# Second layer's attention in an four-layer language-model kernel: POOL masks by position, gate logits in PSUM banks of their own, diagonal blocks stored by token, token-order gathers written out

## The chip, the cores and the metric

One core of a Trainium2 chip runs the whole program in one launch. Its engines are TensorE (PE, with its weight loads as PEld), VectorE (DVE), ScalarE (ACT), GpSimd (POOL) and SyncE (SP), which issues most transfers; POOL issues the indirect ones. Each runs its own queue of instructions and they meet at semaphores. The metric is the device time of one execution in microseconds, as the median of several runs.

## The reference, cut to what matters

Four layers work on 16 sequences of 128 tokens with 128 channels. Each has an attention of its own kind and a feed-forward with experts. The change touches the attention of the second layer, a linear attention whose state is corrected at every token, and the end of all four expert layers, where each token fetches what its experts made.

```python
# second layer's attention: 8 heads of 32, S is a 32 x 32 state per head
def step(S, inp):
    q_t, k_t, v_t, w_t, beta_t, g_t = inp
    Sw = jnp.einsum('bhdm,bhm->bhd', S, w_t)
    S = S - beta_t[:, :, None, None] * jnp.einsum('bhd,bhm->bhdm', Sw, w_t)
    S = S + jnp.einsum('bhd,bhm->bhdm', k_t, v_t)
    res = jnp.einsum('bhgd,bhdm->bhgm', q_t.reshape(B, HKV, G, D) * scale, S)
    return (S, (res * jnp.exp(g_t.reshape(B, HKV, G))[..., None]).reshape(B, H, D))
# beta = 2 sigmoid(x Wbeta' + bbeta), g = log_sigmoid(x Wg' + bg), w normalised per head

# an expert layer's end (two experts per token in the second layer; one or six in others)
gathered = o[jnp.minimum(dest, N * C - 1)]
y_flat = jax.ops.segment_sum(gathered * w[:, None], token, num_segments=BT)
```

The kernel does the 128 steps of a sequence at once. With the products beta w w' of a sequence's tokens as a strictly lower triangular matrix, the steps become a triangular system. Its 32 x 32 diagonal blocks are inverted first, then the system is solved block by block, and the products of keys, values and queries are masked to earlier tokens (or earlier and own).

## The kernel before

Each part is a `Block`, in which every engine has a queue written by hand; a barrier stands at a block's end. A sequence is a tile of 128 tokens on the partitions, and `B` = 16 tiles pass through each block. The change touches these blocks:

- **`combine_block`** (L1079, one per expert layer): POOL fetches rows of the experts' output `o_dram` in token order, one indirect transfer (gather) per tile and pick (L1109), into two halves `u` of a buffer `og`. A loop with a run-time index runs over pairs of halves. Ahead of each half POOL waits until DVE has released it (`used`), copies the half's row numbers from `dest` to the small tile `at` at an address computed from the index (L1105), waits for its own copy (L1107), and then issues the half's gathers: four in the first three layers, six in the last. DVE adds each gather to `h` (L1134, L1138). In all there are 160 gathers in 32 halves: 4, 8, 4 and 16 per layer.
- **`householder_projections`** (L1264): per tile, PE transposes the normalised input into PSUM tile `p_t` (L1321), multiplies it with the weights of keys and values (L1331), of w and queries (L1334), and of beta and gate (L1335); this last product goes into columns 128 to 143 of the same `p_t`. ACT copies the transpose (L1307) and keys and values (L1314). DVE copies w and queries (L1295), adds the bias to beta and gate (L1296), and sums POOL's squares (L1284, L1290). Before the transpose of the tile after next, which overwrites the `p_t`, PE waits until DVE's addition is done.
- **`diagonal_products`** (L1338): the products for the diagonal blocks, negated by DVE (L1389), are stored for every two tiles to `a1_diag_dram` (L1446), which is laid out by pair of tile and head, then token.
- **`invert_and_attend_ahead`** (L1451): SP loads the 128 pairs' diagonal blocks with a pair per partition into `low` (L1488). POOL fills `inv` with identities (L1497). DVE inverts all blocks at once, row by row, in 31 steps of one or two products (L1480) and as many sums (L1482), and SP stores the result (L1490). Meanwhile, per tile, PE transposes and forms products, ACT copies them from PSUM into `bm` and `am` (L1538), POOL multiplies `bm` by the strictly triangular mask `before` and `am` by `up_to` (L1503), each 128 partitions by 8 heads by 128 tokens, and PE applies them (L1593, L1600).
- **`solve_and_attend`** (L1615) follows and is not changed. It starts when the inverses are stored.

## Time and profile before

| | |
|---|---|
| runs | 1716.27, 1716.34 and 1716.84 us; median 1716.34 |
| profiled execution | 1716.89 us, its span 1714.8 us |
| busy share of the span | PE 56%, DVE 52%, PEld 44%, POOL 35%, ACT 28% |
| gathers in token order | 160 in four blocks, 1.26 us from one to the next within a half |
| projections of the second layer | PE from 358.8 us, its last matmul starts at 409.7 us |
| its inversion block | POOL's last mask starts at 549.9 us, DVE's last sum ends near 590.6 us |
| its solving block | from 597.4 us |

Times count from the start of the span. The span is what the profiler saw of the program on the core, and the execution's own time lies 2.1 us above it. An engine's busy share is an average over blocks in which different engines end last. In a timeline row the first number is the start, the second the duration, and the bracket behind gives how long the engine had been idle and what released it; a row with xN merges N neighbours. "issue" stands for time in which the engine waited for nothing that the profile shows.

### The profile page before, as it was taken

How to read it: one execution, taken by the hardware profiler on the slowest of the kernel's cores; microseconds unless marked ns; L12 is line 12 of the kernel's file. 1: busy time of each engine (PE TensorE's matmuls, PEld its weight loads, DVE VectorE, ACT ScalarE, POOL GpSimd, SP SyncE). 2: the span in 40 equal slices, each digit the busy share in tenths (PEclk: the TensorE clock that was granted, in tenths of full speed). 3: DMA queues.
4: the chain of work that ended last, by engine and by line, in shares of the span. 5: the costliest groups of instructions: out<-in, count | busy, mean ns of one | idle time of the engine just before them, and what ended most of it. 6: DMA issues, size and time to landing. Idle time of an engine off the chain costs nothing. (4 is left out here: it accounts for less than half of the span.)

```text
span 1714.8 us, 29501 instructions
## 1 busy us (share of the span) xinstructions
PE 965.4 (56%) x9380; PEld 753.9 (44%) x9381; DVE 888.8 (52%) x3037; ACT 477.4 (28%) x1486; POOL 596.0 (35%) x628
## 2 busy tenths in 40 slices
PE   0397737446775099996082043616622599995221
PEld 0265637424564088885051032505521377774110
DVE  3766254235499723333833455345569667674221
ACT  0222314223364022222031001311110278883000
POOL 3222205312498000000074500540001377774774
PEclk9998858778698555555577555657755699997555
DMA  5000001100300100002231201238006144442112
GB/s 166 0 0 1 0 25 54 39 22 13 89 3 2 55 11 14 14 11 75 98 91 51 60 13 51 72 113 267 0 26 110 36 135 129 134 129 79 47 47 58
DMA packets 142646, 100.61 MB, mean 59 GB/s; under 512 B 48960, under 2 KB 129728, under 8 KB 142144
## 3 DMA queue, kind: packets, MB, share of 16 engines
q1 hardware_dynamic: 126400, 66.08, 14.3%
q0 software_dynamic: 16128, 32.99, 7.0%
q8 instruction: 69, 1.13, 0.3%
q14 instruction: 49, 0.40, 0.1%
HBM read 72.82 MB, written 26.21 MB: 58 GB/s over the span
## 5 line engine op out<-in xcount | busy, mean ns | idle before, releaser
L2680 POOL DMA_INDIRECT L_ffn_x_xg<-L_ffn_xn_dram,L_ffn_who x160 | 153.0, 956 | 99.7 <-POOLq L2512 51.3
L1109 POOL DMA_INDIRECT L_ffn_c_og<-L_ffn_o_dram,L_ffn_c_at x160 | 153.5, 959 | 63.5 <-issue 37.5
L768 POOL IOTA L_ffn_sort_iota_e<- 128x8 f32 (+1 forms) x3 | 0.4, 145 | 371.2 <-POOLq L1863 269.9
L2703 PE MATMUL L_ffn_x_p_h<-L_ffn_wgu,L_ffn_x_xgt 128*128 x320 | 100.9, 439 | 0.0
L1480 DVE TENSOR_TENSOR a1i_terms<-a1i_inv,a1i_low 128x4 f32<-128x4 f32 (+30 forms) x46 | 83.2, 1834 | 12.5 <-DMA a1i_low<-a_diag_dram 11.4
L2807 DVE SCALAR_TENSOR_TENSOR L_ffn_x_hid<-L_ffn_x_sg,L_ffn_x_gate,L_ffn_x_p_h 128x128 f32<-128x128 f32 x160 | 55.6, 347 | 54.8 <-ACT L_ffn_x_sg L2760 53.5
L1138 DVE TENSOR_TENSOR h<-h,L_ffn_c_og 128x128 f32 x96 | 28.2, 294 | 93.3 <-DMA L_ffn_c_og<-L_ffn_o_dram,L_ffn_c_at 93.3
L991 POOL DMA_INDIRECT L_ffn_x_xg<-L_ffn_xn_dram,L_ffn_who x48 | 46.3, 965 | 58.6 <-issue 31.0
L1134 DVE SCALAR_TENSOR_TENSOR h<-L_ffn_c_og,L_ffn_gate,h 128x128 f32 x64 | 22.6, 354 | 82.4 <-DMA L_ffn_c_og<-L_ffn_o_dram,L_ffn_c_at 82.4
L1663 DVE TENSOR_TENSOR a1s_rr<-a1s_p_c,a_kv 32x128 f32<-32x128 f32 x96 | 27.0, 290 | 71.8 <-PE a1s_p_c L1751 67.3
L1710 ACT ACTIVATE a1s_uu<-a1s_p_c 32x128 f32<-32x128 f32 x128 | 32.8, 267 | 103.3 <-PE a1s_p_c L1768 102.9
L2703 PEld LDWEIGHTS L_ffn_x_p_h<-L_ffn_wgu,L_ffn_x_xgt 128*128 128x128 f32 x320 | 55.1, 192 | 13.3 <-issue 0.4
L2755 ACT ACTIVATE L_ffn_x_xgt<-L_ffn_x_p_t 128x128 f32<-128x128 f32 x160 | 32.1, 290 | 95.4 <-PE L_ffn_x_p_t L2696 95.3
L2760 ACT ACTIVATE L_ffn_x_sg<-L_ffn_x_p_h 128x160 f32<-128x160 f32 x160 | 48.5, 305 | 27.5 <-PE L_ffn_x_p_h L2703 27.3
L1938 POOL DMA_INDIRECT L_ffn_x_xg<-L_ffn_xn_dram,L_ffn_who x40 | 38.6, 965 | 44.5 <-POOLq L1936 32.6
L1768 PE MATMUL a1s_p_c<-a1s_rr,a1s_xs 32*32 32x32 f32 x768 | 49.8, 236 | 4.2 <-DVE a1s_rr L1663 3.5
L2775 ACT ACTIVATE L_ffn_x_wd1b<-L_ffn_wd 32x128 f32 x160 | 49.2, 308 | 8.1 <-PE L_ffn_x_p_t L2715 5.7
L1751 PE MATMUL a1s_p_c<-a1s_uu,a1s_lo 32*32 32x32 f32 (+2 forms) x768 | 50.5, 239 | 0.3
L1503 POOL TENSOR_TENSOR a1i_bm<-a1i_bm,before 128x1024 f32<-128x1024 f32 x16 | 50.2, 3138 | 1.3 <-ACT a1i_bm L1538 1.3
L1768 PEld LDWEIGHTS a1s_p_c<-a1s_rr,a1s_xs 32*32 32x32 f32 x768 | 44.4, 149 | 10.2 <-issue 7.8
L1751 PEld LDWEIGHTS a1s_p_c<-a1s_uu,a1s_lo 32*32 32x32 f32 (+2 forms) x768 | 44.6, 151 | 9.0 <-issue 6.8
L122 ACT ACT_TABLE_LOAD x6 | 7.7, 1283 | 139.9 <-PEq L64 103.4
(524 smaller groups left out, 2764.5 us busy)
## 6 DMA issues: line engine op xcount, KB each, us to landing
L_ffn_o_dram<-L_ffn_x_ob SPq DMA_DIRECT2D x104, 128.0 KB
L_ffn_wgu<-in_L_ffn_Wg SPq DMA_DIRECT2D x1, 5120.0 KB, 18.3
L_ffn_wgu<-in_L_ffn_Wu SPq DMA_DIRECT2D x1, 5120.0 KB, 32.4
L_ffn_xn_dram<-L_ffn_xn SPq DMA_DIRECT2D x4, 1024.0 KB, 5.7
L_ffn_wd<-in_L_ffn_Wd SPq DMA_DIRECT2D x4, 1024.0 KB, 13.9
L_ffn_x_xg<-L_ffn_xn_dram,L_ffn_who POOLq DMA_INDIRECT x248, 2.6
L_ffn_w2a<-in_L_ffn_W SPq DMA_DIRECT2D x5, 512.0 KB, 11.0
L_ffn_c_og<-L_ffn_o_dram,L_ffn_c_at POOLq DMA_INDIRECT x160, 2.5
```

The lines of the kernel that those rows point to most:

```text
L991: g.indirect_dma_start(out=xg[:, t % 2, u, :], out_offset=None, in_=xn_dram, in_offset=bass.IndirectOffsetOnAxis(ap=route.who[:, U * t + u ...
L1109: g.indirect_dma_start(out=og[:, u, r, :], out_offset=None, in_=o_dram, in_offset=bass.IndirectOffsetOnAxis(ap=at[:, u, r:r + 1], axis=0)) ...
L1480: return (nc.vector.tensor_tensor(out=terms[:, :, first:last, first:i], in0=inv[:, :, first:last, first:i], in1=low[:, :, i, first:i].unsq ...
L1503: return g.tensor_tensor(out=flat, in0=flat, in1=per_tile(triangle, NH), op=ALU.mult)
L1751: last = nc.tensor.matmul(p_c[block_of(c), r, 0, DH * j:DH * j + DH], lo[0:CK * c, b % 2, r, j, block_of(c)], uu[0:CK * c, b % 2, r, DH * ...
L1768: last = nc.tensor.matmul(p_c[t, r, 1, DH * j:DH * j + DH], xs[t, b % 2, PER * r + j], right, start=True, stop=True)
L1938: g.indirect_dma_start(out=xg[:, t % 2, u, :], out_offset=None, in_=xn_dram, in_offset=bass.IndirectOffsetOnAxis(ap=route.who[:, tile:tile ...
L2680: g.indirect_dma_start(out=xg[:, t % DEEP, u, :], out_offset=None, in_=xn_dram, in_offset=bass.IndirectOffsetOnAxis(ap=route.who[:, U * t ...
L2703: nc.tensor.matmul(p_h[u][:, 0:2 * H], xgt[:, t % 2, u, :], wgu[:, expert(pe, experts, t, u)].rearrange("c e n -> c (e n)"), start=True, s ...
L2760: nc.scalar.activation(sg[:, u, :], p_h[u][:, 0:H], ACT.Silu).then_inc(sg_ready[u], 1)
L2775: last = nc.scalar.activation(wd1b[part, t % 2], wd1[part, expert(act, experts, t, u)].rearrange("p e n -> p (e n)"), ACT.Copy)
L2807: nc.vector.scalar_tensor_tensor(out=hid[:, u], in0=sg[:, u, 0:T], scalar=gate[:, t % 2, u:u + 1], in1=p_h[u][:, H:H + T], op0=ALU.mult, o ...
```

## The change

Four edits are made together.

- The loop of POOL in `combine_block` is written out in Python. A gather reads its row numbers in place, from a column of `dest`; the tile `at`, its copies and semaphores go. POOL waits for the release of a half from its second use on.
- In the projections, beta and gate get PSUM tiles of their own, `p_g`. The transpose waits for ACT's copy `xt_ready` where it waited for `g_done`, and the second projection waits for `g_done` where it waited for `w_done`.
- `a1_diag_dram` is laid out by token, then pair: a store writes 2 KB in one piece per token, and the load picks 128 bytes per token and pair.
- POOL masks with `affine_select`, which keeps an element by its position (column against partition) and sets the others to 0, instead of multiplying by a mask tile.

```diff
-                with g.Fori(0, TURNS) as i:
+                for i in range(TURNS):
                     for u in range(2):
-                        g.wait_ge(used[u], i + 1)
-                        g.tensor_copy(at[:, u, :], dest_c[:, bass.ds((2 * i + u) * R, R)]).then_inc(at_ready[u], 1)
-                        g.wait_ge(at_ready[u], i + 1)
-                        g.nop(nofuse=True)
+                        if i:
+                            g.wait_ge(used[u], i)
                         for r in range(R):
+                            n = (2 * i + u) * R + r
                             g.indirect_dma_start(out=og[:, u, r, :], out_offset=None, in_=o_dram,
-                                                 in_offset=bass.IndirectOffsetOnAxis(ap=at[:, u, r:r + 1], axis=0)
+                                                 in_offset=bass.IndirectOffsetOnAxis(ap=dest_c[:, n:n + 1], axis=0)
...
-    diag_dram = nc.dram_tensor("a1_diag_dram", (PAIRS, T, CK), f32, kind="Internal").ap()
+    diag_dram = nc.dram_tensor("a1_diag_dram", (T, PAIRS, CK), f32, kind="Internal").ap()
...
+        p_g = [s.ps(f"a1p_p_g{u}", [T, 512]) for u in range(2)]
...
-                    nc.vector.tensor_tensor(bg[:, b, :], p_t[b % 2][:, G], bbg[:], ALU.add).then_inc(g_done, 1)
+                    nc.vector.tensor_tensor(bg[:, b, :], p_g[b % 2][:, 0:2 * NH], bbg[:], ALU.add).then_inc(g_done, 1)
...
                     if b >= 2:
-                        pe.wait_ge(g_done, b - 1)
+                        pe.wait_ge(xt_ready, b - 1)
                     nc.tensor.transpose(p_t[b % 2][:, 0:T], xn[:, b, :], K.ident[:]).then_inc(t_ps, 1)
...
                     if b >= 2:
-                        pe.wait_ge(w_done, b - 1)
+                        pe.wait_ge(g_done, b - 1)
                     nc.tensor.matmul(p_wq[b % 2][:], xt[:, b % 2], wwq[:], start=True, stop=True)
-                    nc.tensor.matmul(p_t[b % 2][:, G], xt[:, b % 2], wbg[:], start=True, stop=True).then_inc(w_ps, 1)
+                    nc.tensor.matmul(p_g[b % 2][:, 0:2 * NH], xt[:, b % 2], wbg[:], start=True, stop=True).then_inc(w_ps, 1)
...
-                    sp.dma_start(diag_dram[2 * NH * i:2 * NH * i + 2 * NH].rearrange("p t c -> t p c"),
+                    sp.dma_start(diag_dram[:, 2 * NH * i:2 * NH * i + 2 * NH],
...
-                sp.dma_start(low[:].rearrange("p n i j -> p (n i) j"), diag_dram).then_inc(low_in, 16)
+                sp.dma_start(low[:].rearrange("p n i j -> p (n i) j"), diag_dram.rearrange("t p c -> p t c")
+                             ).then_inc(low_in, 16)
...
-                def masked(m, triangle):
+                def masked(m, keep):
                     flat = m.rearrange("s r j t -> s (r j) t")
-                    return g.tensor_tensor(out=flat, in0=flat, in1=per_tile(triangle, NH), op=ALU.mult)
+                    return g.affine_select(out=flat, in_=flat, compare_op=keep, fill=0.0, base=0,
+                                           pattern=[[0, NH], [1, T]], channel_multiplier=-1)
...
-                    masked(bm[:, b % 2], K.before[:]).then_inc(b_ready, 1)
+                    masked(bm[:, b % 2], ALU.is_gt).then_inc(b_ready, 1)
...
-                    masked(am[:, b % 2], K.up_to[:]).then_inc(a_ready, 1)
+                    masked(am[:, b % 2], ALU.is_ge).then_inc(a_ready, 1)
```

On POOL's queue, in the first layer's `combine_block`, this piece of the difference shows the loop's body before (two halves) and what stands there now (`L_ffn_c_at` is the tile `at`, `L_ffn_c_og` the buffer `og`):

```order
-L1105 ISA
-L1105 COPY L_ffn_c_at<-L_ffn_dest 128x4
-L1109 DMA L_ffn_c_og<-L_ffn_o_dram,L_ffn_c_at 128x128 x4
-L1105 ISA
-L1105 COPY L_ffn_c_at<-L_ffn_dest 128x4
-L1109 DMA L_ffn_c_og<-L_ffn_o_dram,L_ffn_c_at 128x128 x4
-L1102 REGISTER_ALU
-L1102 COMPARE_AND_BRANCH
-L1097 UNCONDITIONAL_BRANCH
+L1096 UNCONDITIONAL_BRANCH
+L1104 DMA L_ffn_c_og<-L_ffn_o_dram,L_ffn_dest 128x128 x16
+L1095 UNCONDITIONAL_BRANCH
```

The sixteen gathers of this layer now stand behind one another, with no copy and no loop between them.

On SP's queue, in the diagonal products and the inversion block, before:

```order
L1446 DMA a_diag_dram<-a1d_neg 128x16x32 x8
L1359 UNCONDITIONAL_BRANCH
L1486 UNCONDITIONAL_BRANCH
L1488 DMA a1i_low<-a_diag_dram 128x4096
L1490 DMA a_inv_dram<-a1i_inv 128x4096
```

And at the same place now:

```order
L1441 DMA a_diag_dram<-a1d_neg 128x512 x8
L1354 UNCONDITIONAL_BRANCH
L1481 UNCONDITIONAL_BRANCH
L1483 DMA a1i_low<-a_diag_dram 128x128x32
L1486 DMA a_inv_dram<-a1i_inv 128x4096
```

No transfer has moved; the pieces of 32 numbers have gone from the stores' shape to the load's.

## Rows read from the trace of the kernel before

**Rows 1.** Timeline of POOL in the last layer's gathers, from one half to the next.

```profile
1576.46 0.20 POOL L1105 COPY L_ffn_c_at<-L_ffn_dest 128x6 int32 x1
1577.41 0.97 POOL L1109 DMA_INDIRECT L_ffn_c_og<-L_ffn_o_dram,L_ffn_c_at  x1 [0.75 <-POOL L_ffn_c_at L1105]
1578.69 0.95 POOL L1109 DMA_INDIRECT L_ffn_c_og<-L_ffn_o_dram,L_ffn_c_at  x1 [0.30 <-issue]
```

**Rows 2.** Instructions of L1097: POOL's drains, ns min/median/max, first and last start.

```profile
L1097 POOLq DRAIN  x4: 5592/6212/13012, 343.3 to 1694.7; - x4
```

**Rows 3.** Timeline of PE in the projections, an inner iteration and the last.

```profile
372.26 0.33 PE L1321 MATMUL a1p_p_t<-ident,a_xn 128*128 128x128 f32 x1 [0.86 <-DVE a_bg L1296]
...
375.31 0.33 PE L1321 MATMUL a1p_p_t<-ident,a_xn 128*128 128x128 f32 x1 [0.87 <-DVE a_bg L1296]
...
407.69 0.29 PE L1335 MATMUL a1p_p_t<-a_wbg,a1p_xt 128*128 128x16 f32 x2
...
409.63 0.29 PE L1335 MATMUL a1p_p_t<-a_wbg,a1p_xt 128*128 128x16 f32 x2
```

**Rows 4.** Timeline: DVE's first product of the inversion; the store of the result.

```profile
464.27 0.22 DVE L1480 TENSOR_TENSOR a1i_terms<-a1i_inv,a1i_low 128x4 f32<-128x4 f32 x1 [11.42 <-DMA a1i_low<-a_diag_dram]
...
590.72 0.33 SPq L1490 DMA_DIRECT2D a_inv_dram<-a1i_inv  x1
```

**Rows 5.** Window of the inversion block: length, busy us and instructions by engine.

```profile
456.00:598.00 142.00, 71.46 (x1901) 60.72 (x1904) 124.27 (x92) 52.91 (x80) 94.87 (x36) 0.76 0.08 31
```

**Rows 6.** Timeline of the inversion block: DVE's early products beside POOL's masks.

```profile
464.71 2.10 DVE L1480 TENSOR_TENSOR a1i_terms<-a1i_inv,a1i_low 128x16 f32<-128x16 f32 x1
...
467.05 0.20 DVE L1480 TENSOR_TENSOR a1i_terms<-a1i_inv,a1i_low 128x36 f32<-128x36 f32 x1
467.11 2.37 POOL L1503 TENSOR_TENSOR a1i_bm<-a1i_bm,before 128x1024 f32<-128x1024 f32 x1 [0.33 <-ACT a1i_bm L1538]
...
467.51 2.05 DVE L1480 TENSOR_TENSOR a1i_terms<-a1i_inv,a1i_low 128x64 f32<-128x64 f32 x1
```

**Rows 7.** Windows with and without masks: DVE's products (L1480), then its sums (L1482).

```profile
464.00:552.00 88.00, 64.19 (x32) 0.93 0.01 3
552.00:591.00 39.00, 18.98 (x14) 0.50 0.00 0
...
464.00:552.00 88.00, 21.92 (x32) 0.93 0.01 3
552.00:591.00 39.00, 19.17 (x15) 0.50 0.00 0
```

**Rows 8.** POOL's waits: us in total, times, longest us.

```profile
POOL L_ffn_c_og L1109 <- POOL L_ffn_c_at L1105: 24.5, 32, 0.8
```

**Rows 9.** Who waited for the projections' PSUM tile: us, times.

```profile
  DVE a_wq L1295: 35.5, 16
...
  PE a1p_p_t L1321: 12.1, 14
```

**Rows 10.** Transfers of the diagonal blocks: count, KB each, us from issue to landing.

```profile
a_diag_dram<-a1d_neg SPq DMA_DIRECT2D x8, 256.0 KB, 3.1
a1i_low<-a_diag_dram SPq DMA_DIRECT2D x1, 2048.0 KB, 7.9
```

**Rows 11.** Windows of stores and load; last three: PE clock, DMA share, GB/s.

```profile
422.80:456.00 33.20, 22.83 (x947) 17.74 (x945) 14.61 (x40) 7.76 (x13) 8.77 (x12) 0.71 0.42 67
456.30:464.30 8.00, 5.51 (x52) 4.55 (x56) 0.03 (x1) 3.58 (x6) 7.08 (x5) 0.50 0.70 262
```

**Rows 12.** POOL's selection for the identities: count, busy us, mean ns, idle before.

```profile
L1497 POOL TENSOR_SCALAR_AFFINE_SELECT a1i_inv<-ones 128x1024 f32<-128x1024 f32 x4 | 4.9, 1260 | 8.4 <-POOLq L1359 8.4
```

**Rows 13.** Timeline of ACT: copies for two neighbouring tiles in the inversion block.

```profile
474.36 1.03 ACT L1538 ACTIVATE a1i_bm<-a1i_p_s 128x1024 f32<-128x1024 f32 x1 [0.83 <-PE a1i_p_s L1579]
...
478.48 1.03 ACT L1538 ACTIVATE a1i_bm<-a1i_p_s 128x1024 f32<-128x1024 f32 x1 [0.52 <-PE a1i_p_s L1579]
```

More of the change, by code:

```diff
@@ L1088, in combine_block @@
     with Space(nc) as s:
-        at = s.sb(name + "_at", [T, 2, R], i32)
         og = s.sb(name + "_og", [T, 2, R, D])
-        at_ready = [s.sem(f"{name}_at_ready{u}") for u in range(2)]
         used = [s.sem(f"{name}_used{u}") for u in range(2)]
@@ L1099, in _ @@
             def _(g):
-                for u in range(2):
-                    g.sem_inc(used[u], 1)
-                with g.Fori(0, TURNS) as i:
+                for i in range(TURNS):
                     for u in range(2):
-                        g.wait_ge(used[u], i + 1)
-                        g.tensor_copy(at[:, u, :], dest_c[:, bass.ds((2 * i + u) * R, R)]).then_inc(at_ready[u], 1)
-                        g.wait_ge(at_ready[u], i + 1)
-                        g.nop(nofuse=True)
+                        if i:
+                            g.wait_ge(used[u], i)
                         for r in range(R):
+                            n = (2 * i + u) * R + r
                             g.indirect_dma_start(out=og[:, u, r, :], out_offset=None, in_=o_dram,
-                                                 in_offset=bass.IndirectOffsetOnAxis(ap=at[:, u, r:r + 1], axis=0)
+                                                 in_offset=bass.IndirectOffsetOnAxis(ap=dest_c[:, n:n + 1], axis=0)
                                                  ).then_inc(got[u][r], 16)
@@ L1267, in householder_projections @@
     F = NH * DH
-    G = slice(T, T + 2 * NH)
     with Space(nc) as s:
```

## The prediction

> **What bounds the kernel now.** I read the cut by stages first, then the order of time at each of the four places that the diff touches, then the waits there. The kernel is a row of blocks with a barrier behind each, so a block costs what its last engine costs, and an edit counts only if it shortens that engine's line.
>
> In the token-order gathers (`combine_block`, four blocks) POOL sets the pace. A gather takes 0.95 us and the next starts 0.30 us later; but between two halves stands a copy of the row numbers, and from the last gather of one half (ended 1576.46) to the first of the next (1577.41) it is 0.95 us [rows 1]. DVE only waits for the data. The last of these blocks ends with POOL too: its drain, begun at 1694.7, lasts 13.0 us, to 1707.7 [rows 2]. So what POOL saves there, the kernel saves.
>
> In the projections (L1321 to L1335) PE sets the pace. An iteration takes 3.05 us (372.26 to 375.31), and PE stands idle for 0.86 us of it until DVE has added the gate logits [rows 3]. The last iteration issues no transpose, so it has no such wait, and takes 1.94 us (407.69 to 409.63) [rows 3].
>
> In the inversion block DVE ends last. Its first product starts at 464.27, when the diagonal blocks have landed, and the result is sent at 590.72 [rows 4]: 126.4 us with hardly an idle moment, 124.27 us busy in the window [rows 5]. But that busy time isn't all work. Next to POOL's masks a product of 16 elements per partition takes 2.10 us and one of 64 takes 2.05; the one of 36 between them, started at 467.05 in a gap of POOL, takes 0.20 [rows 6]. After 552, with POOL done, products cost what sums cost: 14 take 18.98 us, the 15 sums beside them 19.17; before, 32 products take 64.19 us where 32 sums over the same elements take 21.92 [rows 7]. So each product waits for a running mask to end, (64.19 - 21.92) / 32 = 1.32 us on average, 42.3 us in all. Without it the line would be 126.4 - 42.3 = 84.1 us.
>
> **The change, part by part.**
>
> Gathers: 32 copies, the waits behind them and the loops go. The wait is 24.5 us in all, 0.77 each [rows 8]; a half gets shorter by the 0.95 from its predecessor less the ordinary step of 0.30, which stays: 0.65 us [rows 1]. 32 x 0.65 = 20.8 us. The set-up ahead of a block's first gather (semaphores, loop registers) goes too; I count it at nothing, with up to half a microsecond in each of four blocks as its bound. Late next would be the release of a buffer by DVE, which the new loop awaits at the same place as the old one did, two halves back: POOL's idle time before gathers is steps and copies now, so I expect none. I take 20.8; bounds 0 (straight-line code costs something else per half) and 23.
>
> Projections: the transpose now waits for ACT's copy of two iterations ago, which is long done. The second projection's matmul waits for DVE's addition of two iterations ago, which ends 0.86 us into the iteration before. PE waited 12.1 us in 14 transposes for the addition [rows 9]; all of it goes: 3.05 - 0.86 = 2.19 per iteration, which agrees with 1.94 for the one that lacks a transpose. DVE has room, since it waited 35.5 us in 16 iterations for PE here, 2.2 of each 3.05 [rows 9]. I take 12.0 us, bounds 6 (half is found again at another engine) and 13.
>
> Diagonal blocks: the eight stores of 2048 pieces of 128 bytes become stores of 128 rows of 2 KB; the load of 128 rows of 16 KB becomes 16384 pieces of 128 bytes. The stores lie under the products; only the last one's landing, 3.1 us, shows [rows 10]. The eight occupied the transfer engines for 0.42 x 33.2 = 13.9 us, 1.7 each; the load moved the same 2 MB in 0.70 x 8.0 = 5.6 us [rows 11]. An eighth of that is 0.7, so the last landing comes 1.0 earlier. The load, at the stores' price per piece, needs 13.9 us of the engines where it needed 5.6, and lands 7.9 + 8.3 = 16.2 us after its issue instead of 7.9 [rows 10, 11]. Nothing covers it: DVE waits for it [rows 4]. DVE starts 8.3 - 1.0 = 7.3 us later, at 471.6. Bounds: the load no dearer than now (0), and twice that price per piece (22).
>
> Masks: 32 multiplications by POOL become 32 selections. The nearest row is the selection that fills the identity, of the same 128x1024, 1.26 us [rows 12], against 2.37 for a multiplication that met only a product of 0.20 [rows 6]. A selection in place over eight tiles is not in the trace; bounds 1.0 and 2.4, and I take 1.26, whose shape and operation are the same. Does a product of DVE still wait for it? No row shows the two together. I take it that the wait stays, for the whole of a selection, as it does for a multiplication; the bound is no wait.
>
> The Trainium skill has a rule on this, page "SBUF — State Buffer", section "Who interferes with whom": a DVE instruction with two inputs in SBUF contends with a GpSimd instruction that reads SBUF, and the loser blocks for the whole instruction. A selection reads SBUF, so by this rule the wait stays and the sum is the one below; without the rule it is that of the first rival. The trace agrees as far as multiplications go (2.10 against 0.20 us).
>
> With POOL no longer last, PE and ACT set the tokens' pace. While POOL kept up, ACT's copies of two neighbouring tiles started 4.12 us apart (474.36 and 478.48, the fourth and fifth tile) [rows 13]. The sixteenth would start at 474.36 + 12 x 4.12 = 523.8, less the 1.0 from the earlier start; a copy of 1.03 and two selections behind it end at 526.4. Of each 4.12 us POOL holds selections for 2.52, a share of 0.61. Step i of the inversion multiplies 4 i^2 elements per partition up to 16 and 64 i + 4 (i - 16)^2 beyond, 33984 in all and 17296 up to step 24, so about 32 products and half of the 84.1 us lie before the masks end (471.6 + 42 + the waits). Of these 32, 0.61 meet a selection and wait half of one, 0.63 us: 12.3 us. DVE ends at 471.6 + 84.1 + 12.3 = 568.0 instead of 590.7: 22.7 us.
>
> **The sum.** 20.8 + 12.0 + 22.7 = 55.5. The profiled execution took 1716.89 us (span 1714.8, and 2.1 around it), 0.55 above the median of the runs, 1716.34. 1716.34 - 55.5 = 1660.8, say **1661 us**.
>
> **The rivals.**
>
> Selections don't disturb products: 12.3 us more are gained, 1649. For it: the trace shows the disturbance only for an operation of POOL with two inputs. Against: what it shows is a wait for the whole of POOL's instruction, whatever the product's size, and that looks like a road that one of them holds.
>
> Selections cost more in place. At 2.4 the waits are all back and only the later start remains: DVE ends at 590.7 + 7.3 = 598.0, 30 later than forecast, 1691. At 1.8 the wait is 32 x 0.87 x 0.9 = 25.1 instead of 12.3: 1674. For it: the identity's selection reads one column again and again, not a tile. Against: nothing but the row itself.
>
> One place yields nothing: the gathers keep their gap (1682), or half of PE's wait in the projections comes back as one for ACT (1667).
>
> The load is twice as dear as the stores' price: 13.9 us more, less some 3 of waits, since masks end sooner after DVE's start: 1672.
>
> Slower than before: POOL becomes what DVE waits for. While POOL is never idle, DVE gets one product in per selection, so beyond 2.4 us each further microsecond of a selection costs 32. At 2.4 the total is 1691; the 25 us left up to 1716 are used up at 2.4 + 25 / 32 = 3.2 us. Selections of 3.6 us would give 1729. The row says 1.26 and would have to be off by 2.5 times.
>
> **How the numbers follow.** Forecast 0.55 (1654 to 1667), no disturbance 0.12, dearer selections 0.14, one place without effect 0.09, dearer load 0.07, slower 0.03. A measurement here can tell about 0.2%, 3.4 us, from no change. All cases but the last are faster by more; I keep 0.01 for no change, from the dearest selections together with a late load. The range takes in the rival without disturbance and most of the dearer cases: 1646 to 1678, which leaves out about 0.14.
>
> **What would show it.** Right: gathers 1.26 us apart throughout, 96 of them in 121 us in the last block; projections at 2.2 us per iteration, PE waiting for no addition; the load landing some 16 us after its issue; selections of 1.3 us with POOL idle between pairs; small products of DVE still above 1 us where they meet one; the result sent some 96 us after the first product. Wrong: selections above 1.8 us or POOL without gaps; products of 0.2 us throughout (then it is faster than forecast); a load of over 25 us; PE waiting for `xt_ready` or `kv_done` in the projections.

## The result, and the profile after

| | before | after |
|---|---|---|
| median, us | 1716.3 (4 runs, 1708.3 to 1716.8) | 1647.1 (4 runs, 1645.5 to 1650.2) |
| span of the profiled execution, us | 1714.8 | 1645.9 |

The ratio is 0.9618, with a 95% interval of 0.9596 to 0.9640: 3.8% faster. 1661 was forecast, 14 us above the median. The time lies inside the range (1646 to 1678), 1.1 us above its lower end.

Where the 69 us of span went is read from the barriers. The table takes each block from the barrier that opens it to the one that closes it. The set-up block at the program's head, which the change doesn't touch, lasted 1.7 less in this pair of profiles; all other blocks together differ by 0.6 (the first layer's attention 0.9 less, the rest 1.5 more).

| block | before | after | difference | forecast |
|---|---|---|---|---|
| four token-order gathers | 242.0 | 219.8 | -22.2 | -20.8 |
| projections | 53.3 | 37.2 | -16.1 | -12.0 |
| diagonal products and inversion | 185.3 | 155.8 | -29.5 | -22.7 |

**Gathers.** The timeline of POOL in the last layer's gathers, which answers to [rows 1]:

```profile
1543.70 0.95 POOL L1104 DMA_INDIRECT L_ffn_c_og<-L_ffn_o_dram,L_ffn_dest  x1 [0.30 <-issue]
1544.96 0.95 POOL L1104 DMA_INDIRECT L_ffn_c_og<-L_ffn_o_dram,L_ffn_dest  x1 [0.30 <-issue]
```

and POOL's waits in that block (us in total, times, longest; the second line is the wait for the block to begin):

```profile
POOL L_ffn_c_og L1104 <- issue: 28.9, 95, 0.3
POOL L_ffn_c_og L1104 <- POOLq L2668: 16.4, 1, 16.4
```

The pace is even. The 0.75 us waits for a copy [rows 1, 8] are gone, and no wait for a buffer took their place: 95 steps of 0.30 are all that is left.

**Projections.** The timeline of PE, one iteration, which answers to [rows 3]:

```profile
364.14 0.31 PE L1316 MATMUL a1p_p_t<-ident,a_xn 128*128 128x128 f32 x1
364.29 1.02 PE L1326 MATMUL a1p_p_kv<-a_wkv,a1p_xt 128*128 128x512 f32 x2
365.15 1.02 PE L1329 MATMUL a1p_p_wq<-a_wwq,a1p_xt 128*128 128x512 f32 x2
366.01 0.29 PE L1330 MATMUL a1p_p_g<-a_wbg,a1p_xt 128*128 128x16 f32 x2
366.15 0.31 PE L1316 MATMUL a1p_p_t<-ident,a_xn 128*128 128x128 f32 x1
```

No row has an idle time behind it any more, and the iteration takes 2.01 us (364.14 to 366.15), not the 2.19 forecast. The clock matters too: below, windows of PE at the block's start, from after and then from before (PE's busy time, granted clock, DMA share, GB/s).

```profile
353.20:356.20 3.00, 2.78 (x5) 0.50 0.01 3
356.20:359.20 3.00, 3.00 (x8) 0.64 0.00 0
359.20:362.20 3.00, 3.00 (x13) 1.00 0.01 3
```

```profile
358.70:361.70 3.00, 2.74 (x5) 0.50 0.01 3
361.70:364.70 3.00, 2.13 (x5) 0.50 0.00 0
364.70:367.70 3.00, 3.00 (x5) 0.50 0.00 0
367.70:370.70 3.00, 2.13 (x8) 0.96 0.01 3
```

After, PE is busy without a gap and gets its full clock (2.4 GHz) in the third window; before, only in the fourth, with gaps in the second.

**Diagonal blocks and inversion.** DVE's first product, the store of the result, and the transfers, which answer to [rows 4, 10] (the load's 0.1 KB is what the view makes of its pieces; it moves the same 2 MB):

```profile
445.64 0.52 DVE L1475 TENSOR_TENSOR a1i_terms<-a1i_inv,a1i_low 128x4 f32<-128x4 f32 x1 [14.90 <-DMA a1i_low<-a_diag_dram]
...
539.52 0.33 SPq L1486 DMA_DIRECT2D a_inv_dram<-a1i_inv  x1
```

```profile
a_diag_dram<-a1d_neg SPq DMA_DIRECT2D x8, 256.0 KB, 2.1
a1i_low<-a_diag_dram SPq DMA_DIRECT2D x1, 0.1 KB, 12.3
```

The line from first product to store is 93.9 us long, where 96.4 was forecast, and it begins 12.5 us behind the block's barrier (433.1), where before it was 8.1 (456.2 to 464.3). How the products fare beside the selections is seen as in [rows 7], by windows with selections (to 505.4) and without: first the products (L1475), then the sums (L1477).

```profile
445.00:505.40 60.40, 33.85 (x34) 0.98 0.02 4
505.40:540.00 34.60, 16.74 (x12) 0.55 0.00 0
...
445.00:505.40 60.40, 24.23 (x34) 0.98 0.02 4
505.40:540.00 34.60, 16.88 (x13) 0.55 0.00 0
```

Beside selections, 34 products cost 33.85 - 24.23 = 9.6 us more than as many sums over the same elements. POOL's rows show what they meet: a selection of 1.09 us, and idle time between pairs.

```profile
478.57 1.09 POOL L1499 TENSOR_SCALAR_AFFINE_SELECT a1i_bm<-a1i_bm 128x1024 f32<-128x1024 f32 x1 [0.76 <-ACT a1i_bm L1535]
479.62 2.34 POOL L1499 TENSOR_SCALAR_AFFINE_SELECT a1i_am<-a1i_am 128x1024 f32<-128x1024 f32 x1
```

The second, of the same shape, takes 2.34: the wait goes both ways, and POOL has to sit out a product of DVE.

### The profile page after: what moved, and what is told of

Read it like the earlier page. It is cut to its first block and busy times, and to the rows that moved or that the text cites. A ratio compares the mean times of both kernels' runs of the same rounds, so it can differ in the third digit from the quotient of the medians.

```text
span 1645.9 us, 29346 instructions
## 1 busy us (share of the span) xinstructions
PE 957.6 (58%) x9380; PEld 750.3 (46%) x9381; DVE 855.2 (52%) x3037; ACT 475.9 (29%) x1486; POOL 538.6 (33%) x596
## 5 line engine op out<-in xcount | busy, mean ns | idle before, releaser
L1104 POOL DMA_INDIRECT L_ffn_c_og<-L_ffn_o_dram,L_ffn_dest x160 | 152.4, 953 | 118.6 <-PEq L1095 54.8
L2700 PE MATMUL L_ffn_x_p_h<-L_ffn_wgu,L_ffn_x_xgt 128*128 x320 | 101.9, 443 | 0.0
L1133 DVE TENSOR_TENSOR h<-h,L_ffn_c_og 128x128 f32 x96 | 28.3, 294 | 83.4 <-DMA L_ffn_c_og<-L_ffn_o_dram,L_ffn_dest 83.2
L1475 DVE TENSOR_TENSOR a1i_terms<-a1i_inv,a1i_low 128x4 f32<-128x4 f32 (+30 forms) x46 | 50.6, 1126 | 15.9 <-DMA a1i_low<-a_diag_dram 14.9
L2757 ACT ACTIVATE L_ffn_x_sg<-L_ffn_x_p_h 128x160 f32<-128x160 f32 x160 | 48.4, 304 | 28.0 <-PE L_ffn_x_p_h L2700 27.3
L1765 PEld LDWEIGHTS a1s_p_c<-a1s_rr,a1s_xs 32*32 32x32 f32 x768 | 44.4, 149 | 10.2 <-issue 7.8
L2715 PE MATMUL L_ffn_x_p_t<-L_ffn_wd,L_ffn_x_ht 128*128 x320 | 46.4, 288 | 0.0
```

The costliest lines, as they stand in the source:

```text
L1104: g.indirect_dma_start(out=og[:, u, r, :], out_offset=None, in_=o_dram, in_offset=bass.IndirectOffsetOnAxis(ap=dest_c[:, n:n + 1], axis=0) ...
L1475: return (nc.vector.tensor_tensor(out=terms[:, :, first:last, first:i], in0=inv[:, :, first:last, first:i], in1=low[:, :, i, first:i].unsq ...
L1765: last = nc.tensor.matmul(p_c[t, r, 1, DH * j:DH * j + DH], xs[t, b % 2, PER * r + j], right, start=True, stop=True)
L2700: nc.tensor.matmul(p_h[u][:, 0:2 * H], xgt[:, t % 2, u, :], wgu[:, expert(pe, experts, t, u)].rearrange("c e n -> c (e n)"), start=True, s ...
L2715: nc.tensor.matmul(p_t[u][:, 3], ht[:, u], wd0[:, expert(pe, experts, t, u)].rearrange("p e n -> p (e n)"), start=False, stop=True).then_i ...
L2757: nc.scalar.activation(sg[:, u, :], p_h[u][:, 0:H], ACT.Silu).then_inc(sg_ready[u], 1)
```

## The experiments

Each ratio is to the kernel before as timed in the same session. Its median was 1715.9 to 1716.3 us in all sessions but one, where it was 1709.8. Four of the kernels below were timed in that one: those with the wait put back, with fills, with the layout undone and with the copies put back. Their medians are only roughly comparable with the changed kernel's 1647.1, and the blocks of the profiles decide.

**Each part alone, on the kernel before.** Four kernels, each the kernel before with one part of the diff. For the masks that is

```diff
...
-                    return g.tensor_tensor(out=flat, in0=flat, in1=per_tile(triangle, NH), op=ALU.mult)
+                    return g.affine_select(out=flat, in_=flat, compare_op=keep, fill=0.0, base=0,
+                                           pattern=[[0, NH], [1, T]], channel_multiplier=-1)
...
```

> The kernel before with POOL's masks as selections alone; diagonal blocks still stored by pair. Theory 1 (selections of about 1.09 us, products still wait for a running one): DVE starts as before, at about 464.3, and its line takes some 94 to 95 us instead of 126.4, so the block and the kernel get 31 to 32 us shorter, about 1685 us. Theory 2 (the block's 28 us come in good part from the new layout): clearly less than 28 us here. Theory 3 (the prediction's sizes, 96.4 us of line): 30 us less, 1686, and the selections at 1.26.

> The kernel before with the diagonal blocks stored by token alone. Theory 1 (the load of 128-byte pieces costs what it cost in the changed kernel): last store lands 2.1 us after its issue instead of 3.1, the load 12.3 instead of 7.9, DVE starts 3 to 3.5 later; some 2 of these are given back since one or two products fewer meet a mask; 0 to +3.5 us, 1716 to 1720. Theory 2 (the layout gains): below 1713. By the prediction's price the load would land 16.2 us after its issue and DVE would start 7.3 later: 1720 to 1724.

> The kernel before with the gate logits in banks of their own alone. Theory 1 (PE without gaps also gets the full clock some 4 to 5 us sooner): iteration 2.0 us, block 53.3 to about 37.2, 16 us less, about 1700. Theory 2 (the earlier clock came by chance or from the other parts): iteration 2.0 but first two iterations as slow as before: 12.5 to 13 us less, about 1703.5.

> The kernel before with the token-order gathers written out alone. Theory 1: the four blocks lose 20 to 22 us, about 1695. Theory 2 (part of the gain in the changed kernel came with something else): under 18 us.

| kernel | median, us | ratio to before, 95% | its own blocks, difference in us |
|---|---|---|---|
| masks alone | 1681.1 | 0.9804 (0.9779 to 0.9828) | diagonal products and inversion -30.1 |
| layout alone | 1715.0 | 0.9997 (0.9986 to 1.0008) | the same two +1.7 |
| projections alone | 1699.5 | 0.9895 (0.9879 to 0.9912) | projections -15.9 |
| gathers alone | 1692.1 | 0.9869 (0.9845 to 0.9894) | four blocks -22.2 |

Theory 1 holds for projections and gathers, in their sizes too, and for the layout, which came out at no measurable difference where 0 to +3.5 us was expected. For the masks the two blocks alone (-30.1) would fit theory 3 as well; theory 1 is told from it by the selections, 1.09 us, and by DVE's line from the first product to the store of the result, 94.8 us (461.87 to 556.62), where 96.4 and 1.26 were theory 3's. The masks give all of the inversion's gain and a little more, and the layout gives nothing. The layout's load lands after 12.3 us here too, and its loss is made small, as expected, by the waits. DVE's products in this block cost 80.2 us in all with the layout alone, against 64.19 + 18.98 = 83.2 before [rows 7]:

```profile
L1480 DVE TENSOR_TENSOR a1i_terms<-a1i_inv,a1i_low 128x4 f32<-128x4 f32 (+30 forms) x46 | 80.2, 1769 | 15.9 <-DMA a1i_low<-a_diag_dram 14.9
```

The four kernels' differences in their own blocks sum to 30.1 - 1.7 + 15.9 + 22.2 = 66.5, against 67.8 in the changed kernel: the parts add up, with no cooperation to speak of. The medians alone would add to 77; blocks that no edit touches differ by 1.5 to 3 us from run to run (the set-up block: 30.0 in the profile of before, 27.3 to 28.8 in the others), so the blocks are the better measure.

The projections need care. In the kernels with masks or layout alone that block is as it was before, and yet lasts 51.6 us instead of 53.3, because the full clock came sooner. Windows of PE with the layout alone:

```profile
356.40:359.40 3.00, 2.79 (x5) 0.50 0.01 3
359.40:362.40 3.00, 2.14 (x6) 0.60 0.00 0
362.40:365.40 3.00, 2.14 (x9) 1.00 0.01 3
```

So 1.7 of the 16.1 us goes with the late clock in the profile of before, and some 14.2 is the edit's at an equally early clock (51.6 to 37.4, the projections alone). Whether the edit also makes the clock come earlier is the next question.

**What in the projections is the cost: the wait, the bank, the clock?** One kernel puts only the wait back into the changed kernel; the other keeps the wait of the kernel before and gives PE something to do ahead of it, in a bank that nobody reads.

```diff
# the changed kernel
-                        pe.wait_ge(xt_ready, b - 1)
+                        pe.wait_ge(g_done, b - 1)
                     nc.tensor.transpose(p_t[b % 2][:, 0:T], xn[:, b, :], K.ident[:]).then_inc(t_ps, 1)
# the kernel before
+                        nc.tensor.matmul(p_x[:, 0:2 * D], K.ident[:], xn[:, 0:2, :], start=True, stop=True)
                         pe.wait_ge(g_done, b - 1)
```

> The changed kernel, with gate logits in banks of their own, but the transpose waits again for the addition of two iterations ago. Theory 1 (the wait is the whole cost): iteration back to about 3.05 us and the full clock late again, as before: projections block about 53 us instead of 37.2, about 1663. Theory 2 (sharing the bank costs too): iteration between 2.0 and 3.0.

> The kernel before with one matmul more per iteration of the projections, 128x256 into a bank that nobody reads, issued ahead of the transpose's wait for the addition, so that it fills most of PE's idle 0.86 us and changes no wait. Theory 1 (the idle time keeps the clock low): the full clock comes about 5 us after the block's start instead of 9.5, and the block is 1 to 4 us shorter at an unchanged 3.05 us per iteration. Theory 2 (the clock rises when it does for another reason): full clock at 9.5 us, block as before or longer.

With the wait back the block lasts 53.6 us and the kernel 1662.6 (0.9716, 0.9678 to 0.9754, against before): the wait is the whole cost, banks of their own without it are worth nothing. PE's timeline there has the gap of [rows 3] again, 3.04 us from transpose to transpose:

```profile
377.04 0.33 PE L1316 MATMUL a1p_p_t<-ident,a_xn 128*128 128x128 f32 x1 [0.87 <-DVE a_bg L1291]
...
380.08 0.33 PE L1316 MATMUL a1p_p_t<-ident,a_xn 128*128 128x128 f32 x1 [0.86 <-DVE a_bg L1291]
```

The filler left the kernel's time as it was (1.0002, 0.9987 to 1.0017) but shortened the block to 51.1 us, and the full clock came in the second and third window:

```profile
357.10:360.10 3.00, 2.72 (x5) 0.50 0.01 3
360.10:363.10 3.00, 2.66 (x10) 0.87 0.00 0
363.10:366.10 3.00, 2.66 (x11) 1.00 0.01 3
```

That is what theory 1 expected, but it is weaker evidence than it looks: two kernels with the gaps got the clock nearly as soon (above). In the five profiles with gaps it was full from about the third window twice (masks or layout alone) and from about the fourth three times (before, gathers alone, the wait put back); in the eight profiles without gaps and the one with filler, by the third each time. So it came late in three of five and in none of the nine others; whether the gaps are the reason is not shown. What the filler saved was lost in the two blocks behind it (+2.0 and +2.6 us). Why is left open, but these blocks are as long in other profiles that have no filler and leave them unedited: 45.9 us for the diagonal products with the masks alone, 143.1 for the inversion with the projections alone.

**Does a product wait for a selection because POOL reads?** In the changed kernel each selection becomes a fill, which writes the same tile and reads nothing:

```diff
-                    return g.affine_select(out=flat, in_=flat, compare_op=keep, fill=0.0, base=0,
-                                           pattern=[[0, NH], [1, T]], channel_multiplier=-1)
+                    return g.memset(flat, 0.0)
```

> The changed kernel with each selection replaced by a fill with zero of the same 128x1024 tile, so the masks are not computed and the output is not the reference's. POOL now only writes. Theory 1 (a product waits for an instruction of POOL that reads SBUF): products cost what sums over the same elements cost, the 9.6 us of waits are gone, inversion block some 9 to 10 us shorter, about 1637 us. Theory 2 (it waits for any instruction of POOL in SBUF): products still wait, on average for half of a fill where they meet one, block shorter only as far as fills are shorter than 1.09 us.

The inversion block fell from 113.1 to 103.7 us (the kernel to 1642.5; its first layer's attention lasted 2.5 longer than in the profile of after, which hides part of it). DVE's products and sums, then half of POOL's fills:

```profile
L1475 DVE TENSOR_TENSOR a1i_terms<-a1i_inv,a1i_low 128x4 f32<-128x4 f32 (+30 forms) x46 | 41.4, 927 | 15.8 <-DMA a1i_low<-a_diag_dram 14.8
L1477 DVE TENSOR_REDUCE a1i_inv<-a1i_terms 128x4 f32<-128x4 f32 (+30 forms) x46 | 41.1, 921 | 1.1
...
L1499 POOL MEMSET a1i_bm<- 128x1024 f32 x16 | 15.2, 952 | 36.9 <-ACT a1i_bm L1534 36.9
```

POOL is nearly as busy, with 32 fills of 0.95 us, and the products cost what the sums cost: 41.4 against 41.1, where it was 50.6 with selections. Theory 1 stands, theory 2 falls. The rule that the prediction took from the Trainium skill ("SBUF — State Buffer", "Who interferes with whom") says just that: a product with two inputs in SBUF contends with an instruction of GpSimd that reads SBUF, "not with one that only writes it". These rows agree, for selections (0.28 us per product) and for fills (none).

**What the layout costs in the changed kernel.** Its three lines undone; the first of them is

```diff
...
-                    sp.dma_start(diag_dram[:, 2 * NH * i:2 * NH * i + 2 * NH],
+                    sp.dma_start(diag_dram[2 * NH * i:2 * NH * i + 2 * NH].rearrange("p t c -> t p c"),
...
```

> The changed kernel with the diagonal blocks stored by pair again. Theory 1 (the layout costs, since the load at the block's head lies open): last store lands 1 later, load 4.4 sooner, some 0.7 of waits more: 2 to 3 us faster than the changed kernel, about 1644.5. Theory 2 (the layout gains under the selections): 1 to 5 us slower than the changed kernel.

The median is 1644.7 (0.9601, 0.9570 to 0.9633), 2.4 us below that of the changed kernel, but in the session in which the kernel before was 6.5 us faster too. The intervals overlap, and the medians' own ratios say the opposite (0.9619 here, 0.9597 for the changed kernel), so the time doesn't settle it, and that 1644.5 was expected may be luck; the blocks settle it as far as one pair of profiles can, for theory 1: 153.1 us for the two instead of 155.8. The rows that make the difference:

```profile
443.82 0.17 DVE L1475 TENSOR_TENSOR a1i_terms<-a1i_inv,a1i_low 128x4 f32<-128x4 f32 x1 [11.46 <-DMA a1i_low<-a_diag_dram]
...
a_diag_dram<-a1d_neg SPq DMA_DIRECT2D x8, 256.0 KB, 3.0
a1i_low<-a_diag_dram SPq DMA_DIRECT2D x1, 2048.0 KB, 8.0
```

With that layout the diagonal block lasts 1.6 us longer (44.3 instead of 42.7) and DVE starts 8.1 us behind the barrier (443.8 - 435.7) instead of 12.5.

**Was it the copy or the loop in the gathers?** The changed kernel, its gathers written out, with the copy and its wait put back for each half:

```diff
...
+                        g.tensor_copy(at[:, u, :], dest_c[:, n:n + R]).then_inc(at_ready[u], 1)
+                        g.wait_ge(at_ready[u], i + 1)
+                        g.nop(nofuse=True)
...
```

> The changed kernel with the gathers written out, but the row numbers of each half still copied to a tile of their own and waited for. Theory 1 (the copy and its wait made the gap): gap of 1.9 us between halves again, about 20 us slower than the changed kernel, about 1667. Theory 2 (the loop and its registers made it): gap stays at 1.25, about 1647. In between: a part for each.

1667.6 us (0.9746, 0.9709 to 0.9782), 20.5 more than the changed kernel. The four blocks last 240.0 us: 20.2 of the 22.2 are the copies and their waits. The gap is that of [rows 1]:

```profile
1544.53 0.19 POOL L1105 COPY L_ffn_c_at<-L_ffn_dest 128x6 int32<-128x6 int32 x1
1545.47 0.98 POOL L1109 DMA_INDIRECT L_ffn_c_og<-L_ffn_o_dram,L_ffn_c_at  x1 [0.75 <-POOL L_ffn_c_at L1105]
```

The other 2.0 us, 0.3 to 0.7 per block, go with the loop. They don't grow with its turns (0.5 in the first block with two, 0.5 in the last with eight), which points to its set-up.

**Can the load be taken off the head of DVE's line?** Two attempts, and on top of the second a third edit, to the selections. The first issues each load right behind its own store, and fills the identities at the head of POOL's queue in that block:

```diff
...
                                  neg[:, 2 * i:2 * i + 2].rearrange("t u h c -> t (u h) c")).then_inc(stored, 16)
+                    sp.wait_ge(stored, 16 * i + 16)
+                    r = slice(2 * NH * i, 2 * NH * i + 2 * NH)
+                    sp.dma_start(low[r].rearrange("p n i j -> p (n i) j"), diag_dram[r]).then_inc(low_in, 16)
...
```

> The changed kernel with blocks stored by pair, each sixteen pairs' blocks loaded in the diagonal products' block, right behind their own store, and the identities filled there too. Theory 1 (the load lies open at the head of DVE's line): DVE starts some 8 to 10 us sooner; one or two us of waits more, since more products meet a selection; 6 to 9 us faster than the changed kernel, about 1640. Theory 2 (DVE isn't late because of the load, or POOL's, ACT's and PE's line becomes the bound): under 3 us faster.

1653.9 us (0.9638, 0.9617 to 0.9659). The interval overlaps that of the changed kernel, but the two blocks last 162.1 us instead of 155.8: it is slower. Theory 1 failed as a whole; theory 2 named the outcome, but neither of its reasons. DVE does start only 3.6 us behind the barrier, but the diagonal block lasts 56.0 us instead of 42.7. Each store now waits on SP's queue for the load ahead of it, and beside the loads a store lands after 5.0 us instead of 3.1 [rows 10]:

```profile
412.94 0.32 SPq L1452 DMA_DIRECT2D a1i_low<-a_diag_dram  x1
413.30 0.42 SPq L1448 DMA_DIRECT2D a_diag_dram<-a1d_neg  x1
418.21 0.32 SPq L1452 DMA_DIRECT2D a1i_low<-a_diag_dram  x1
...
a_diag_dram<-a1d_neg SPq DMA_DIRECT2D x8, 256.0 KB, 5.0
a1i_low<-a_diag_dram SPq DMA_DIRECT2D x8, 256.0 KB, 4.3
```

A pair of sequences takes 5.3 us on SP (412.94 to 418.21), where the eight stores of the kernel with the layout undone are issued 4.4 us apart on average (401.81 to 432.39). This pace is 6.0 of the 11.7 us by which the block is longer than there (56.0 against 44.3), and the later landing of the last store some 2. But 2.9 are the identities' doing. POOL's four selections run in the first 5.3 us of the block, and instructions of DVE beside them take two to five times as long as with the layout undone, so PE starts later by as much:

```profile
390.33 5.31 POOL L1361 TENSOR_SCALAR_AFFINE_SELECT a1i_inv<-ones 128x1024 f32<-128x1024 f32 x4 [0.75 <-POOLq L1275]
392.70 1.81 DVE L1383 TENSOR_TENSOR a_wq<-a_wq,a1d_rw 128x256 f32<-128x256 f32 x2
394.43 1.35 DVE L1401 TENSOR_SCALAR a_bg<-a_bg 128x256 f32<-128x256 f32 x1
```

With the layout undone the two last rows take 0.76 and 0.28 us. So the run tests two edits at once. The second attempt fills the identities behind POOL's other work, and has three loads, each issued behind a later store:

```diff
...
+        stored = [s.sem(f"a1d_stored{u}") for u in range(3)]
+        parts = 0, 5, 7, 8
...
+                def load(u):
+                    sp.wait_ge(stored[u], 16 * (parts[u + 1] - parts[u]))
+                    r = slice(2 * NH * parts[u], 2 * NH * parts[u + 1])
+                    sp.dma_start(low[r].rearrange("p n i j -> p (n i) j"), diag_dram[r]).then_inc(low_in, 16)
...
+                    if i in parts[1:]:
+                        load(parts.index(i) - 1)
+                load(2)
...
```

> The changed kernel with blocks stored by pair, loaded in three parts (80, 32 and 16 pairs) once their stores have landed, each part issued behind a later store so that no store waits for a load; the identities are filled in the diagonal products' block. Theory 1 (the load at the head of DVE's line is the cost, and the earlier try lost because each store waited for the load before it): the last store is issued as early as with the blocks stored by pair alone, the last part lands some 3 to 4 us after its issue instead of 8, DVE starts 4 to 5 us sooner than there; about 1640. Theory 2 (small loads beside stores cost the transfer engines so much that the stores are late): no gain over 1644.7, or a loss.

1645.8 us (0.9593, 0.9576 to 0.9611): no gain. DVE starts 4.7 us behind the barrier instead of 8.1, but the diagonal block lasts 5.3 us longer (49.6). It isn't the stores that were late. PE stood still in the midst of a row of 64 matmuls that have no wait between them:

```profile
427.44 0.33 PE L1435 MATMUL a1d_p_d<-a_wt 32*32 32x32 f32 x19
433.94 0.77 PE L1435 MATMUL a1d_p_d<-a_wt 32*32 32x32 f32 x45 [6.17 <-issue]
```

The row says "issue", which is a wait for nothing that the profile shows. The block has such gaps in the kernel with the blocks stored by pair and loaded once, too, seven at these matmuls, of 2.0 us at most; the one of 6.2 comes 4 us after the first load, of 1.25 MB, was issued (423.5). In the queues' view there is one transfer of the kind "instruction" in the neighbourhood, in the half microsecond from 431.0 (packets, MB, share of 16 engines):

```profile
q8 instruction: 1, 0.02, 15.7%
```

15.7% of 16 times 0.5 us is 1.3 us: it ended near 432.4, and PE went on at 433.9. Eight such transfers fall into this block, mostly 4 to 5 us apart; this one began 8.9 us after the one ahead of it. That PE had run out of instructions fits more than this row: in the profiles of all fourteen kernels together PE has 60 gaps of over 0.6 us at these matmuls, and every one ends 1.3 to 1.7 us after such a transfer has ended. That the transfer came late because it stood behind the load's pieces is argued. It happened twice: with three loads and shorter selections (below) the stall comes at the same place, 4.2 us long, and its transfer began 8.1 us after the one ahead, where in the other twelve kernels the transfers of this block begin at most 6.0 us apart. But no run changes the load alone. Neither theory holds as it was put: the stores were late because PE was.

**Shorter selections.** On top of the three loads, each selection in four pieces:

```diff
...
+                    for two in (flat[:, n:n + 2] for n in range(0, NH, 2)):
+                        last = g.affine_select(out=two, in_=two, compare_op=keep, fill=0.0, base=0,
+                                               pattern=[[0, 2], [1, T]], channel_multiplier=-1)
...
```

> The kernel with three loads, and each selection cut into four of two tiles (128x256). Theory 1 (a product waits for the one instruction of POOL that runs): the wait of a product that meets one falls from half of 1.09 us to half of about 0.3, DVE's waits from about 10 us to 3 to 5, 5 to 7 us faster than the kernel with three loads. Theory 2 (POOL keeps the road from one instruction to the next while it has work): waits stay, and selections cost more by their fixed part: same, or up to 3 us slower than the kernel with three loads.

1643.4 us (0.9574, 0.9561 to 0.9587), 2.4 less than with three loads; the inversion block fell from 105.8 to 101.9, less than expected. The products' cost fell from 51.3 to 47.3 us, against sums of 41.1, so the waits went from 10.2 to 6.2. The products, then POOL's pieces:

```profile
L1490 DVE TENSOR_TENSOR a1i_terms<-a1i_inv,a1i_low 128x4 f32<-128x4 f32 (+30 forms) x46 | 47.3, 1054 | 9.4 <-DMA a1i_low<-a_diag_dram 8.3
...
L1508 POOL TENSOR_SCALAR_AFFINE_SELECT a1i_am<-a1i_am 128x256 f32<-128x256 f32 x64 | 38.2, 630 | 0.0
L1508 POOL TENSOR_SCALAR_AFFINE_SELECT a1i_bm<-a1i_bm 128x256 f32<-128x256 f32 x64 | 35.0, 578 | 14.2 <-ACT a1i_bm L1544 14.1
```

A product waits for the piece that runs, not for the whole row of pieces: none takes over 0.27 us longer than its sum, where with whole selections some take 0.93 longer. So theory 1 is right in kind. But POOL's line pays: a piece takes 0.40 us (median), not 0.3, so four take 1.6 instead of 1.09, and each can in turn be held by a product. POOL is 73 us busy with 128 pieces instead of 44 with 32 selections, and so works beside more products. This is the fastest of the kernels that compute the whole reference: its interval ends where that of the changed kernel begins (0.9587 and 0.9596). It overlaps those of the layout undone and of three loads, and there the two blocks speak for it, with 149.7 us against 153.1 and 155.4. The blocks stored by pair and loaded once, with selections in pieces, would avoid PE's stall as well; that was not run.

## Why the prediction was right, and where its sizes were off

**The mechanism** was right at each of its places: POOL's line in the gathers, PE's wait in the projections, DVE's line in the inversion with waits that shrink but stay. What could have been late next wasn't: no buffer in the gathers, and 0.2 us in one wait of PE for ACT in the projections. Of the rivals, dearer selections fell to the rows of 1.09 us, the slower case with them, and the dearer load to a landing after 12.3 us. The one without disturbance fell to the 9.6 us of waits, and to the fills, which took 9.4 us more out of the block.

**That the time lies in the range is in part luck.** It is below the 1654 to 1667 to which the forecast's 0.55 was given, and only 1.1 us above the lower end of the range, which was set for the rival without disturbance (1649). By the time alone that rival fits better than the forecast; only the rows and the fills tell them apart.

**Gathers**, 20.8 against 22.2. The 0.65 us per half was sound: the copies put back cost 20.2. The 2.0 besides go with the loops, whose set-up the prediction named with a bound of half a microsecond in each of four blocks (0.3 to 0.7 came out), and counted at nothing.

**Projections**, 12.0 against 16.1, outside its bounds (6 to 13). The step that failed is "all of it goes: 3.05 - 0.86 = 2.19". The iteration fell to 2.01: the gap also costs the overlap of the two matmuls at its sides, since without it the second starts before the first has ended. In the kernel before, the last product of an iteration (its row stands between the two transposes of [rows 3]) starts 1.16 us ahead of the next transpose:

```profile
374.15 0.29 PE L1335 MATMUL a1p_p_t<-a_wbg,a1p_xt 128*128 128x16 f32 x2
375.31 0.33 PE L1321 MATMUL a1p_p_t<-ident,a_xn 128*128 128x128 f32 x1 [0.87 <-DVE a_bg L1296]
```

After the change it is 0.14 (366.01 to 366.15). So 1.02 us of the step went where the row shows 0.87 idle. The last iteration of [rows 3], 1.94, which the prediction took as agreement, was nearer. That is worth about 2 us over the block, and 1.7 to 1.9 goes with the clock that came late in the profile of before, which the prediction didn't consider.

**Diagonal blocks**: stores as forecast (2.1 us, and the block 1.4 shorter), but the load landed after 12.3 us, not 16.2. The failed step is the stores' price per piece applied to a load. In its windows the load of 16384 pieces took 0.84 x 12.0 = 10.1 us of the engines, against 13.9 for the stores of as many [rows 11]:

```profile
433.50:445.50 12.00, 9.52 (x120) 7.99 (x120) 0.00 (x0) 6.17 (x10) 8.23 (x8) 0.50 0.84 176
```

DVE's start behind the barrier moved by 4.5 us instead of 8.3: 3.8 us of the miss.

**Masks**: a selection in place took 1.09 us, not the 1.26 of the identity's, and the waits came to 9.6 us, not 12.3. The rule of the prediction, the share of time with a selection by half of one, gives 34 x 0.53 x 0.55 = 9.9 with 1.09 (two of them in the 4.08 us between 478.57 and 482.65, the next pair): so the duration was the error, not the rule. Product by product, 15 of the 34 took over 0.15 us longer than their sums, by 0.60 us on average. The line was 93.9 us instead of 96.4, 2.5 of the miss.

The miss of 14 us is thus 6.8 in the inversion (3.8, 2.5 and 0.4 from the stores), 4.1 in the projections, 1.4 in the gathers, and the rest in blocks that the change doesn't touch. All four parts erred to the same side, and so added up. In two of them the unknown had been taken from a dearer neighbouring row (the stores' pieces for the load's, the identity's selection for one in place); the other two left something out (the overlap and the clock; the loops' set-up).

## What to carry to other kernels

When an engine's busy time holds waits, price them by a twin operation that doesn't wait: here sums over the same elements showed 42 us of waits in the products, and then told after each edit what was left. A wait in a row of matmuls costs more than its idle time, because the overlap of the two matmuls at its sides goes as well (here 1.02 us instead of 0.87). Before a transfer is moved under other work, ask what else uses the same queue and the same transfer engines: both attempts to hide the load lost more in the diagonal block than DVE gained.

## What the runs showed of the hardware that was not expected

- 2 MB in 16384 pieces of 128 bytes cost the transfer engines 13.9 us as stores and 10.1 as a load; a load of as much by 16 KB rows cost 5.6.
- A fill by POOL (0.95 us, 128x1024) doesn't hold up DVE's products at all; a selection in place of nearly the same length (1.09) does, and is itself drawn out to 2.3 us by one.
- The identities' selections on POOL drew out instructions of DVE with one input as well: a TENSOR_SCALAR of 128x256 took 1.35 us beside them and 0.28 without.
- PE stood still for 6.2 us within a row of matmuls without waits, about the time that a load of 1.25 MB occupied the transfer engines; a transfer of the kind "instruction" ended 1.5 us before it went on. All 60 gaps of over 0.6 us at these matmuls, in the profiles of fourteen kernels, end 1.3 to 1.7 us after such a transfer.
- With the same code and gaps, PE's full clock came in the third 3 us window of the projections in two profiles and in the fourth in three; without gaps never later than the third.
